# C copied to all partitions by DMA, a third of its products on GpSimd, packed first loads and new orders in a Mamba-and-experts kernel on 8 cores

## The chip, the cores and the metric

The kernel runs on one Trainium2 chip, the same program on all 8 cores, each core with one sequence of the batch of eight. No core waits for another. The metric is the time on the device in microseconds (us) of the slowest core.

## The reference

A sequence x (1024 tokens of 128) passes four blocks; each begins with a normalisation over the 128 features. What matters here is the first one, a selective state space layer with 256 channels and 16 states:

```python
dA = jnp.exp(delta[..., None] * A)
dBu = delta[..., None] * Bm[:, :, None, :] * u[..., None]

def step(state, inp):
    dA_t, dBu_t, c_t = inp
    state = state * dA_t + dBu_t
    y_t = jnp.einsum('bdn,bn->bd', state, c_t)
    return (state, y_t)
```

Here u is silu of a causal convolution of four taps, delta is a softplus of a projection of u, and Bm and Cm (16 values a token each) are projections of u. The output y + u * D is gated by silu(z), projected and added to x. The second block is a gated network with three hidden layers of 512, the third a linear recurrence in chunks of 16 tokens with sigmoid gates, the fourth a mixture of 8 experts of which a token uses two. Scales and shifts of blocks two to four and of the first normalisation come from a vector of the core ("modulation").

## The kernel before

All activations lie with the features on the partitions and the tokens along the free axis, so the scan over tokens is one instruction of VectorE per state and half of the channels. The tokens are cut into three chunks of 256, 512 and 256 (`CHUNKS`). For each chunk the kernel goes through 16 states; one state of one chunk is a **tick**, 48 in all, numbered g or k. A tick k is:

- GpSimd (L1013) makes the state input `state[k % 6] = du * b_sb`, both halves of the channels in one instruction, three ticks ahead. `b_sb` holds row n of B on all 128 partitions: SyncE's queue copies it there by DMA from a scratch in HBM (L523), six buffers deep. The first four are made by TensorE instead ("b_first"). Before it uses a state buffer again, GpSimd waits for the product that read it and saves the last column (L1005).
- ScalarE (L817) makes exp(delta * A) in PSUM, for each half.
- VectorE scans each half in place (L1127) and multiplies both by C (L1140) into `prod`, four buffers deep.
- C on all partitions is made by TensorE: a matmul (L606) with a selecting row spreads row n of C, kept as three bf16 parts (`bc3`), into the PSUM tile `c_all`. There is one such tile, so matmul g waits for product g - 1. The three parts of B and C are made once a chunk by ScalarE (bc_hi, bc_cast, bc_mid) and VectorE (bc_rest L1194, bc_cast L1198, bc_lo L1202).
- TensorE adds the products up in PSUM by transposing matmuls (L591).

Each engine runs its own list in order. The lists are written out by hand: `BEFORE` holds the steps that prepare a chunk (one place per chunk), `BEHIND` the steps of the other blocks (one place per rest r; `RESTS` cuts the tokens into four rests of 256, the first for chunk 0, two for chunk 1, the last for chunk 2). A place is a number in thirds of ticks: 3 * t + k is third k of tick t, and a step at 54.5 stands behind third 0 of tick 18. E is TensorE, S ScalarE, V VectorE, G GpSimd. The transposes of product k stand at 3 * (k + 2), VectorE's product k at 3 * (k + 1) + 2. The last tick of all ends at 152; steps at 153 and later stand behind it in the list. Steps of rest r need the y of their chunk, so none of r = 1 or 2 can run before the last product of chunk 1.

In the other blocks "gate" and "gated" are one matmul for each of four tiles, "hidden1" and "hidden2" four matmuls for each of four tiles, all with 256 tokens; "centre" and "spread" are the two halves of a normalisation, and "root" is its reciprocal root on GpSimd (L1041, L1043). Matmul results go through `BANKS` = 3 PSUM banks in turn while ticks run and through 6 behind them; a matmul waits until the reader three uses back is done.

In the setup SyncE's queue loads the constants, the first 256 tokens, W1, W2, the rest of x, the modulation weights and W3, in this order; ScalarE's queue loads the rows of the convolution, the vectors and the first two columns of the modulation weights. TensorE warms up (7 matmuls, L543), centres chunk 0 (L634), does two columns of modulation (L536) and then spreads the convolution rows (L549). VectorE waits for that modulation before it scales chunk 0; then TensorE transposes it (L642).

## Time and profile before

| | us |
|---|---|
| median of 3 runs (272.82 to 274.17) | 272.92 |
| the profiled execution | 274.68 |
| its span on the slowest core, 6 | 272.9 |
| spans of the eight cores | 268.0 to 272.9 |
| TensorE busy | 233.7 (86%) |
| VectorE busy | 187.1 (69%) |
| ScalarE busy | 173.7 (64%) |
| GpSimd busy | 117.7 (43%) |

The rows below are of core 6. PE is TensorE (PEld its weight loads), DVE VectorE, ACT ScalarE, POOL GpSimd, SPq SyncE's queue of DMA issues. Times are us from the first instruction, means of one instruction are ns. A matmul in float32 stands as two records. A group that is named by its first buffers can hold several shapes; where shapes are kept apart, 128x512 is both halves of 256 tokens and 128x1024 both halves of 512. Idle time of an engine is put down to what ended it.

### The profile page before, as it was taken

How to read it: one execution, taken by the hardware profiler on the slowest of the kernel's cores; microseconds unless marked ns; L12 is line 12 of the kernel's file. 1: busy time of each engine (PE TensorE's matmuls, PEld its weight loads, DVE VectorE, ACT ScalarE, POOL GpSimd, SP SyncE). 2: the span in 40 equal slices, each digit the busy share in tenths (PEclk: the TensorE clock that was granted, in tenths of full speed). 3: DMA queues.
4: the chain of work that ended last, by engine and by line, in shares of the span. 5: the costliest groups of instructions: out<-in, count | busy, mean ns of one | idle time of the engine just before them, and what ended most of it. 6: DMA issues, size and time to landing. Idle time of an engine off the chain costs nothing.

```text
span 272.9 us, 3959 instructions; the slowest of 8 cores (268.0 to 272.9 us)
## 1 busy us (share of the span) xinstructions
PE 233.7 (86%) x1156; PEld 182.7 (67%) x1156; DVE 187.1 (69%) x377; ACT 173.7 (64%) x387; POOL 117.7 (43%) x144
## 2 busy tenths in 40 slices
PE   6798999976359948997979779999999999897795
PEld 5385775454149836786858568788897888674564
DVE  0113767689999999899897989743063318677683
ACT  3016644998877897868877697983645765277250
POOL 1100586577992959996342766001023222241100
PEclk9999659997958995899998999999999999999799
DMA  7993327408232131411101100000000000000011
GB/s 120 323 322 135 79 32 78 46 5 204 68 92 62 57 101 41 56 42 58 38 25 55 40 1 2 0 0 2 0 0 0 1 4 0 1 2 0 1 38 41
DMA packets 8327, 14.84 MB, mean 54 GB/s; under 512 B 1089, under 2 KB 5601, under 8 KB 8178
## 3 DMA queue, kind: packets, MB, share of 16 engines
q1 hardware_dynamic: 8016, 14.41, 21.9%
q10 hardware_dynamic: 290, 0.17, 0.4%
q8 instruction: 10, 0.16, 0.3%
q14 instruction: 11, 0.09, 0.1%
HBM read 13.99 MB, written 0.59 MB: 53 GB/s over the span
## 4 chain that ended last, share of the span: by engine, by line
PE 52%; DVE 16%; ACT 13%; issue 8%; POOL 6%; DMA 3%; ACTq 1%; DVEq 0%; POOLq 0%
PE bank L626 16%; DVE state L1127 6%; PE bank L621 4%; DVE prod L1140 4%; PE da L626 4%; PE y L591 3%; PE bank L679 3%; ACT da L817 3%; ACT L789 3%; POOL state L1013 3%; PE bank L634 3%; DMA h<-in_wmod 3%; PE c_all L626 3%; PE c_all L606 2%; PE bank L687 2%
## 5 line engine op out<-in xcount | busy, mean ns | idle before, releaser
L1013 POOL TENSOR_TENSOR state<-du,b_sb 128x512 f32<-128x512 f32 (+1 forms) x48 | 78.3, 1638 | 26.2 <-ACT b_sb L892 21.3
L1127 DVE TENSOR_TENSOR_SCAN state<-da,carry,state 128x512 f32<-128x512 f32 (+1 forms) x64 | 62.5, 1004 | 5.4 <-ACT da L817 4.8
L817 ACT ACTIVATE da<-delta,neg_a 128x256 f32<-128x256 f32 (+1 forms) x96 | 51.5, 546 | 22.0 <-DVE state L1127 20.6
L1140 DVE TENSOR_TENSOR prod<-state,c_all 128x512 f32<-128x512 f32 (+1 forms) x48 | 40.5, 843 | 6.7 <-PE c_all L606 3.2
L591 PE MATMUL y<-C,prod 128*128 128x128 f32 x256 | 40.1, 295 | 0.0
L591 PEld LDWEIGHTS y<-C,prod 128*128 128x128 f32 x256 | 33.8, 154 | 4.7 <-issue 1.8
L606 PE MATMUL c_all<-bc,sel_c 96*128 96x256 bf16 (+1 forms) x48 | 15.9, 331 | 20.5 <-DVE prod L1140 20.5
L789 ACT ACT_TABLE_LOAD x24 | 30.8, 1283 | 2.5 <-issue 2.1
L1041 POOL TENSOR_SCALAR var<-var 128x2 f32<-128x2 f32 x20 | 4.7, 234 | 61.2 <-ACT xn L823 61.2
L626 PE MATMUL bank<-g,W 128*128 128x256 f32 x128 | 30.0, 382 | 1.1 <-ACT g L944 0.7
L626 PEld LDWEIGHTS bank<-g,W 128*128 128x128 f32 x128 | 23.7, 190 | 5.3 <-ACT g L944 1.3
L626 PE MATMUL bank<-h,W 128*128 128x256 f32 x112 | 26.5, 386 | 0.0
L606 PEld LDWEIGHTS c_all<-bc,sel_c 96*128 96x128 bf16 x48 | 4.7, 99 | 29.1 <-issue 28.6
L1127 DVE TENSOR_TENSOR_SCAN state<-da,state 128x256 f32<-128x256 f32 x32 | 20.5, 671 | 4.5 <-ACT da L817 2.4
L626 PEld LDWEIGHTS bank<-h,W 128*128 128x128 f32 x112 | 21.2, 195 | 2.9 <-ACT h L944 0.2
L621 PE MATMUL bank<-hc,W 128*128 128x256 f32 x66 | 19.3, 401 | 1.4 <-DVE h L1230 1.4
L679 PE MATMUL bank<-h,w_conv 128*128 128x256 f32 (+1 forms) x48 | 17.3, 498 | 0.0
L823 ACT ACTIVATE xn<-bank 128x128 f32<-128x128 f32 x30 | 8.0, 272 | 11.5 <-PE bank L634 11.4
L1043 POOL TENSOR_TENSOR rstd<-var,minus_half 128x2 f32<-128x2 f32 x20 | 14.5, 726 | 1.7
L1048 POOL TENSOR_TENSOR h<-h 128x256 f32<-128x256 f32 x4 | 3.9, 979 | 25.7 <-DVE h L1255 25.7
L952 ACT ACTIVATE g<-bank,V 128x256 f32<-128x256 f32 x26 | 11.6, 467 | 4.5 <-PE bank L626 3.9
L621 PEld LDWEIGHTS bank<-hc,W 128*128 128x128 f32 x66 | 11.5, 198 | 4.1 <-DVE h L1230 2.2
(214 smaller groups left out, 397.8 us busy)
## 6 DMA issues: line engine op xcount, KB each, us to landing
b_sb<-b_rows SPq DMA_DIRECT2D x16, 256.0 KB, 3.4
b_sb<-b_rows SPq DMA_DIRECT2D x28, 128.0 KB, 3.6
W<-in_w SPq DMA_DIRECT2D x1, 3524.0 KB, 21.4
W<-in_w SPq DMA_DIRECT2D x1, 736.0 KB, 8.1
h<-in_wmod SPq DMA_DIRECT2D x1, 640.0 KB, 10.8
out<-x_in SPq DMA_DIRECT2D x4, 128.0 KB, 1.8
x_in<-in_x SPq DMA_DIRECT2D x1, 384.0 KB, 9.5
W<-in_w SPq DMA_DIRECT2D x1, 256.0 KB, 6.8
```

Source lines behind the costliest of these rows:

```text
L591: last = nc.tensor.matmul(y_of(c, j, d), prod[:, k % PRODS, d, j * P:(j + 1) * P], ident, start=False, is_transpose=True, stop=(n == NS - ...
L606: nc.tensor.matmul(c_all[:, 0:T], sel_c[:, n:n + 1].to_broadcast([SPLIT * 2 * NS, P]), bc3[:, t0:t0 + T], start=True, stop=True).then_inc( ...
L621: filled(nc.tensor.matmul(take(pe, name)[0:m, 0:T], lhs, rhs, start=True, stop=True), name)
L626: last = nc.tensor.matmul(o[0:m, 0:T], lhs, rhs, start=(k == 0), stop=(k == len(pairs) - 1))
L679: last = nc.tensor.matmul(o[:, 0:T], w_conv[:, k, i * P:(i + 1) * P], h_at(t0, T, TAPS - 1 - k), start=(k == 0), stop=(k == TAPS - 1))
L789: nc.scalar.preload_act_table_set(name)
L817: nc.scalar.activation(da[d][:, 0:T], delta[:, d, t0:t0 + T], ACT.Exp, scale=neg_a[:, d * NS + n:d * NS + n + 1]).then_inc(s["da"], 1)
L952: nc.scalar.activation(own(dst, r)[:, i], o[:, 0:T], ACT.Identity if batched(r, kind) else func, scale=v(scale, i) if scale else 1.0).then ...
L1013: nc.gpsimd.tensor_tensor(state[:, k % RING, :, 0:T], du[:, :, t0:t0 + T], b_sb[:, k % SPREADS, None, 0:T].to_broadcast([P, ND, T]), ALU.m ...
L1043: nc.gpsimd.tensor_tensor(rstd[:, tiles], var[:, tiles], minus_half[:, tiles], ALU.pow).then_inc(sr["r_rstd"], 1)
L1127: nc.vector.tensor_tensor_scan(tile, da[d][:, 0:T], tile, carry[:, n, d:d + 1] if c else 0.0, ALU.mult, ALU.add).then_inc(s["state"], 1)
L1140: nc.vector.tensor_tensor(prod[:, k % PRODS, :, 0:T], state[:, k % RING, :, 0:T], c_all[:, None, 0:T].to_broadcast([P, ND, T]), ALU.mult). ...
```

## The change

- **C by DMA.** The scratch in HBM now holds the 32 rows of B and C in float32. SyncE's queue copies row n of C to all partitions, into `c_sb` in SBUF, four buffers deep; the copy for product k waits for product k - 4, and in the queue it stands before the copy of B for k + 3. The first two are made by TensorE ("c_first"), the tile `c_all`, its matmuls and the three-part copy of B and C are gone.
- **Products.** GpSimd makes products 2, 5, 8, ... 47 (`on_pool`), in its list behind the state input of k + 4; VectorE makes the other 32. Both read `state` and `c_sb`.
- **Loads.** Constants, vectors and the first 256 tokens are one load; the first two modulation columns come with W1; w_out and b_in move from W2 to the head of W3.
- **Setup.** VectorE begins with w_conv(0) and waits for the modulation only after the scaling. The rows of the convolution are spread in two parts, one before and one after the centring; 5 warm matmuls instead of 7 stand first, and 4 and 2 more stand later.
- **Banks.** The PSUM bank of `c_all` makes a fourth one.
- **Orders.** All places in `BEFORE` and `BEHIND` are new. On TensorE, the setup of chunk 1 up to its convolution now stands before the first transposes. Below are some of the lines that change; the four numbers are the places for r = 0 to 3.

```diff
-W1_PARTS = [("w_in", 2 * DI)]
-W2_PARTS = [("w_x", ND * DI), ("w_dt", ND * DI), ("w_bc", ND * 2 * NS), ("w_out", DI), ("b_in", P)]
-W3_PARTS = [("w1", HID), ("w2", HID), ("h1", NM * HID), ("h2", NM * HID), ("w3", NM * P),
+W1_PARTS = [("wmod0", 2 * P), ("w_in", 2 * DI)]
+W2_PARTS = [("w_x", ND * DI), ("w_dt", ND * DI), ("w_bc", ND * 2 * NS)]
+W3_PARTS = [("w_out", DI), ("b_in", P), ("w1", HID), ("w2", HID), ("h1", NM * HID), ("h2", NM * HID), ("w3", NM * P),
...
-C_PARTS = [("ident", P), ("centre", P), ("mean", 1), ("sel_c", NS), ("sel_g", EXPERTS), ("iota", EXPERTS)]
+C_PARTS = [("ident", P), ("centre", P), ("mean", 1), ("sel_g", EXPERTS), ("iota", EXPERTS)]
...
-PAIRED = [0] * NC
+C_SPREADS = 4
+POOL_EVERY = 3
+C_BEHIND = 3
 DBU_AHEAD, DA_AHEAD = 3, 1
-FIRST = 4
 STATES = 512 // CHUNKS[0][1]
-WARM = 7
+FIRST = 2 * STATES
+C_FIRST = STATES
+WARM, WARM_SCALE, WARM_DT = 5, 4, 2
 
...
-    ("V", ("gated", 3), (80.8, 154, 123.8, 170)), ("E", ("hidden1", 0), (82.333, 156, 124.833, 188)),
-    ("S", ("hidden1", 0), (80.75, 157, 128.333, 185)), ("E", ("hidden1", 1), (82.667, 157, 127.5, 191)),
-    ("S", ("hidden1", 1), (85.5, 160, 128.667, 189)), ("E", ("hidden1", 2), (83.333, 159, 130.667, 192)),
-    ("E", ("hidden2", 0), (91.5, 162, 142.25, 197)), ("S", ("hidden2", 0), (93.5, 165, 150.5, 194)),
-    ("E", ("hidden2", 1), (92.333, 166, 142.5, 200)), ("S", ("hidden2", 1), (93.75, 169, 153, 196)),
-    ("E", ("hidden2", 2), (92.667, 168, 142.75, 201)), ("S", ("hidden2", 2), (97.333, 171, 154, 198)),
-    ("E", ("spread", 2), (146.5, 185, 186, 215)), ("S", ("mod", 2), (155, 184, 183, 208)),
+    ("V", ("gated", 0), (81.2, 126.333, 153, 164)), ("E", ("gated", 1), (74.7, 128.286, 153, 186)),
+    ("V", ("gated", 1), (81.4, 126.5, 154, 165)), ("E", ("gated", 2), (74.8, 128.429, 156, 187)),
+    ("V", ("gated", 2), (81.6, 126.667, 155, 166)), ("E", ("gated", 3), (74.9, 128.571, 157, 188)),
+    ("V", ("gated", 3), (81.8, 126.833, 156, 167)), ("E", ("hidden1", 0), (83.2, 131.333, 163, 190)),
+    ("S", ("hidden1", 0), (85.5, 134.5, 166, 192)), ("E", ("hidden1", 1), (83.4, 131.667, 164, 192)),
+    ("S", ("hidden1", 1), (86.333, 137.5, 172, 194)), ("E", ("hidden1", 2), (83.6, 134.5, 166, 193)),
+    ("S", ("hidden1", 2), (86.667, 153, 173, 195)), ("E", ("hidden1", 3), (83.8, 137.333, 167, 195)),
+    ("E", ("hidden2", 0), (92.2, 154, 171, 197)), ("S", ("hidden2", 0), (92.5, 161, 179, 199)),
+    ("E", ("hidden2", 1), (92.4, 155, 174, 198)), ("S", ("hidden2", 1), (93.5, 162, 182, 201)),
+    ("E", ("hidden2", 2), (92.6, 158, 175, 202)), ("S", ("hidden2", 2), (96.5, 164, 183, 204)),
+    ("E", ("spread", 2), (161, 176, 204, 217)), ("S", ("mod", 2), (165, 180, 203, 214)),
+    ("E", "outw", (5.696, None, None)), ("V", "outw", (13.5, None, None)), ("E", ("b_first", 0), (5.478, None, None)),
...
+def on_pool(k):
+
+    return k % POOL_EVERY == POOL_EVERY - 1
+
+
+def pool_prods(k):
+
+    return (k + 1) // POOL_EVERY
...
-BANKS, TAIL_BANKS = 3, 6
+BANKS, TAIL_BANKS = 4, 6
...
+        def multiplied(eng, k):
+
+            if on_pool(k):
+                eng.wait_ge(s["prod_g"], pool_prods(k))
+            else:
+                eng.wait_ge(s["prod"], k + 1 - pool_prods(k))
+
+        def multiply(eng, k):
+
+            c, n, t0, T = tick_of(k)
+            if k < C_FIRST:
+                eng.wait_ge(s["c_first"], 1)
+            else:
+                eng.wait_ge(s[f"c_spread{k % C_SPREADS}"], 16 * ((k - C_FIRST) // C_SPREADS + 1))
+            eng.wait_ge(s["state"], ND * (k + 1))
+            if k >= PRODS:
+                eng.wait_ge(s["y_sum"], sums(k - PRODS))
+            return (prod[:, k % PRODS, :, 0:T], state[:, k % RING, :, 0:T],
+                    c_sb[:, k % C_SPREADS, None, 0:T].to_broadcast([P, ND, T]), ALU.mult)
+
...
-                sp.dma_start(C[:], consts).then_inc(ld["consts"], 16)
-                sp.dma_start(x_in[:, 0:n], x[:, 0:n]).then_inc(ld["x0"], 16)
+                sp.dma_start(HEAD[:, 0:HEAD_COLS], head).then_inc(ld["head"], 16)
                 sp.dma_start(W1[:], w1s).then_inc(ld["w1"], 16)
                 sp.dma_start(W2[:], w2s).then_inc(ld["w2"], 16)
-                sp.dma_start(x_in[:, n:L], x[:, n:L]).then_inc(ld["x1"], 16)
-                sp.dma_start(wm[:, 2 * P:], wmod[:, 2 * P:]).then_inc(ld["wmod1"], 16)
+                sp.dma_start(x_in[:, n:L], x).then_inc(ld["x1"], 16)
+                sp.dma_start(wm, wmod).then_inc(ld["wmod1"], 16)
                 sp.dma_start(W3[:], w3s).then_inc(ld["w3"], 16)
-                for k in range(FIRST, NS * NC):
+                def rows_out(c):
+                    t0, T = CHUNKS[c]
+                    sp.wait_ge(s["bc_f"], c + 1)
+                    sp.dma_start(scratch[:, t0:t0 + T], bc_f[0:2 * NS, t0:t0 + T]).then_inc(s["bc_out"], 16)
+                    sp.wait_ge(s["bc_out"], 16 * (c + 1))
+
+                def spread_b(k):
                     c, n, t0, T = tick_of(k)
-                    if n == (0 if c else FIRST):
-                        sp.wait_ge(s["bc_f"], c + 1)
-                        sp.dma_start(scratch[:, t0:t0 + T], bc_f[0:NS, t0:t0 + T]).then_inc(s["bc_out"], 16)
-                        sp.wait_ge(s["bc_out"], 16 * (c + 1))
                     if k >= SPREADS:
                         sp.wait_ge(s["dbu"], k - SPREADS + 1)
                     sp.dma_start(b_sb[:, k % SPREADS, 0:T], scratch[n:n + 1, t0:t0 + T].to_broadcast([P, T])).then_inc(
                         s[f"b_spread{k % SPREADS}"], 16)
+
+                def spread_c(k):
+                    c, n, t0, T = tick_of(k)
+                    if k >= C_SPREADS:
+                        multiplied(sp, k - C_SPREADS)
+                    sp.dma_start(c_sb[:, k % C_SPREADS, 0:T],
+                                 scratch[NS + n:NS + n + 1, t0:t0 + T].to_broadcast([P, T])).then_inc(
+                        s[f"c_spread{k % C_SPREADS}"], 16)
+
+                for k in range(FIRST, NS * NC + C_BEHIND):
+                    if k < NS * NC:
+                        c, n, t0, T = tick_of(k)
+                        if n == (0 if c else FIRST):
+                            rows_out(c)
+                    if k - C_BEHIND >= C_FIRST:
+                        spread_c(k - C_BEHIND)
+                    if k < NS * NC:
+                        spread_b(k)
...
-                    if third == 2 and 0 <= g < NS * NC:
-                        c, n, t0, T = tick_of(g)
-
-                        pe.wait_ge(s["sel_c"], 1)
-                        pe.wait_ge(s["bc"], c + 1)
-                        if g >= 1:
-                            pe.wait_ge(s["prod"], g)
-                        else:
-                            pe.wait_ge(s["dtx"], 1)
-                        nc.tensor.matmul(c_all[:, 0:T], sel_c[:, n:n + 1].to_broadcast([SPLIT * 2 * NS, P]),
-                                         bc3[:, t0:t0 + T], start=True, stop=True).then_inc(s["c_full"], 1)
-                    if third == 0 and 0 <= g - 3 < NS * NC and paired(g - 3) and (g - 3) % 2:
-                        if (g - 3) % NS == 1:
-                            start_sums((g - 3) // NS)
-                        pe.wait_ge(s["pair"], pairs(g - 3))
-                        transposes(g - 4)
-                    if third == 0 and 0 <= g - 2 < NS * NC and not paired(g - 2):
+                    if third == 0 and 0 <= g - 2 < NS * NC:
 
                         if (g - 2) % NS == 0:
                             start_sums((g - 2) // NS)
-                        pe.wait_ge(s["prod"], g - 1)
+                        multiplied(pe, g - 2)
                         transposes(g - 2)
...
-                pe.wait_ge(ld["consts"], 16)
+                pe.wait_ge(ld["rows"], 16)
+                spread_rows(0)
+                pe.wait_ge(ld["head"], 16)
                 for phase, c, st in plan["E"]:
                     {"tick": tick, "before": before, "behind": behind}[phase](c, st)
                     if (phase, c, st) == ("before", 0, "in_centre"):
-
+                        spread_rows(1)
                         pe.wait_ge(s["cond"], 1)
-                        pe.wait_ge(ld["wmod0"], 16)
+                        pe.wait_ge(ld["w1"], 16)
                         modulation(modp, 0, 2).then_inc(s["mod"], 1)
-                        prepare_conv()
+                        warm(WARM_SCALE)
+                    elif (phase, c, st) == ("before", 0, "in_spread"):
+                        warm(WARM_DT)
...
+                    if third == 2 and 0 <= g - 1 < NS * NC and on_pool(g - 1):
+                        nc.gpsimd.tensor_tensor(*multiply(pool, g - 1)).then_inc(s["prod_g"], 1)
...
-                    if third == 2 and 0 <= g - 1 < NS * NC:
-                        k = g - 1
-                        c, n, t0, T = tick_of(k)
-
-                        dve.wait_ge(s["state"], ND * g)
-                        dve.wait_ge(s["c_full"], k + 1)
-                        if k >= PRODS:
-                            if paired(k - PRODS) and k % 2:
-                                dve.wait_ge(s["pair"], pairs(k - PRODS))
-                            else:
-                                dve.wait_ge(s["y_sum"], sums(k - PRODS))
-                        nc.vector.tensor_tensor(prod[:, k % PRODS, :, 0:T], state[:, k % RING, :, 0:T],
-                                                c_all[:, None, 0:T].to_broadcast([P, ND, T]), ALU.mult).then_inc(
-                            s["prod"], 1)
+                    if third == 2 and 0 <= g - 1 < NS * NC and not on_pool(g - 1):
+                        nc.vector.tensor_tensor(*multiply(dve, g - 1)).then_inc(s["prod"], 1)
...
-                prepare_first()
+                prepare_conv(0)
                 for phase, c, st in plan["V"]:
                     {"tick": tick, "before": before, "behind": behind}[phase](c, st)
                     if (phase, c, st) == ("before", 0, "in_scale"):
-                        prepare_conv(0)
+                        prepare_mod()
                         prepare_conv(1)
```

## Rows read from the trace of the kernel before

**Rows 1.** Busy time by stretch: from:to and length, then busy us (count) per engine, clock, DMA.

```profile
0.00:29.00 29.00, 23.21 (x79) 16.61 (x80) 5.92 (x14) 8.67 (x20) 2.88 (x13) 1.00 0.74 213
29.00:75.70 46.70, 36.77 (x159) 24.12 (x158) 37.77 (x73) 34.25 (x71) 33.83 (x38) 0.84 0.43 74
75.70:139.10 63.40, 53.87 (x284) 44.52 (x284) 60.35 (x59) 49.37 (x86) 45.88 (x43) 0.85 0.24 60
139.10:183.80 44.70, 39.14 (x231) 32.60 (x232) 35.86 (x60) 37.33 (x82) 18.63 (x22) 0.96 0.06 17
183.80:272.90 89.10, 80.69 (x407) 64.90 (x405) 47.19 (x173) 44.05 (x130) 16.44 (x30) 0.98 0.02 7
```

**Rows 2.** The same view, VectorE's products (L1140) alone.

```profile
29.00:75.70 46.70, 10.64 (x16) 0.84 0.43 74
75.70:139.10 63.40, 19.13 (x16) 0.85 0.24 60
139.10:183.80 44.70, 10.69 (x16) 0.96 0.06 17
```

**Rows 3.** Groups of instructions (first row: page): count, busy us, mean ns, idle before, releaser.

```profile
L606 PE MATMUL c_all<-bc,sel_c 96*128 96x256 bf16 (+1 forms) x48 | 15.9, 331 | 20.5 <-DVE prod L1140 20.5
...
L1013 POOL TENSOR_TENSOR state<-du,b_sb 128x512 f32<-128x512 f32 x32 | 40.6, 1277 | 24.9 <-ACT b_sb L892 21.3 <-DVE prod L1140 2.3
...
L1013 POOL TENSOR_TENSOR state<-du,b_sb 128x1024 f32<-128x1024 f32 x16 | 37.7, 2358 | 1.3
...
L1127 DVE TENSOR_TENSOR_SCAN state<-da,carry,state 128x512 f32<-128x512 f32 x32 | 39.5, 1268 | 1.7 <-ACT da L817 1.1 <-POOL state L1013 0.3
...
L1140 DVE TENSOR_TENSOR prod<-state,c_all 128x512 f32<-128x512 f32 x32 | 21.3, 666 | 6.7 <-PE c_all L606 3.2 <-issue 2.2 <-DVE state L1127 1.1
...
L1140 DVE TENSOR_TENSOR prod<-state,c_all 128x1024 f32<-128x1024 f32 x16 | 19.1, 1196 | 0.0
...
L1005 POOL COPY carry<-state 128x2 f32<-128x2 f32 x32 | 6.5, 202 | 14.1 <-DVE prod L1140 14.1
...
L1043 POOL TENSOR_TENSOR rstd<-var,minus_half 128x2 f32<-128x2 f32 x20 | 14.5, 726 | 1.7
```

**Rows 4.** Timeline (start, us, engine, line): the old copy's steps beside GpSimd.

```profile
29.84 0.73 DVE L1198 CAST bc_m<-xc 32x256 bf16<-32x256 f32 x1
...
31.12 0.42 DVE L1202 TENSOR_TENSOR bc<-xc,bc_m 32x256 bf16<-32x256 f32 x1 [0.55 <-ACT bc L906]
...
69.71 2.35 POOL L1013 TENSOR_TENSOR state<-du,b_sb 128x1024 f32<-128x1024 f32 x1
...
71.57 1.04 DVE L1202 TENSOR_TENSOR bc<-xc,bc_m 32x512 bf16<-32x512 f32 x1
...
72.01 0.65 POOL L1005 COPY carry<-state 128x2 f32<-128x2 f32 x1
...
135.61 1.27 POOL L1013 TENSOR_TENSOR state<-du,b_sb 128x512 f32<-128x512 f32 x1
...
135.97 1.19 DVE L1202 TENSOR_TENSOR bc<-xc,bc_m 32x256 bf16<-32x256 f32 x1
```

**Rows 5.** Timeline: TensorE in the setup, GpSimd's third state input.

```profile
8.81 0.98 PE L536 MATMUL da<-cond,h 128*128 128x1 f32 x4 [2.66 <-DMA h<-in_wmod]
...
9.73 3.77 PE L549 MATMUL y<-prod,ones 1*128 1x512 f32 x4
...
13.43 0.69 PE L642 MATMUL bank<-C,xc 128*128 128x128 f32 x2
...
34.94 5.14 POOL L1013 TENSOR_TENSOR state<-du,b_sb 128x512 f32<-128x512 f32 x4 [1.31 <-ACT b_sb L892]
```

**Rows 6.** Chain that ended last, in order of time: one hidden step.

```profile
171.90 1.73 PE bank L626 x8
```

**Rows 7.** DMA queues and issues, 36 to 50 us, then queue of 60 to 75 us.

```profile
q1 hardware_dynamic: 1027, 0.94, 62.9%
...
b_sb<-b_rows SPq DMA_DIRECT2D x8, 128.0 KB, 4.6
...
q1 hardware_dynamic: 1007, 1.84, 51.1%
```

155 lines of the change are left out of this document (62 added, 93 removed), and 131 rows, old and new, of tables (BEFORE, BEHIND).

## The prediction

> **What bounds the kernel now.** I first cut the span at the moments that the design sets: the first scan (29.0 us), the end of the last product of each of the three chunks (75.7, 139.1 and 183.8), and the end. The view of busy time by stretch, with these cuts [rows 1], and the same view for the products alone, 16 in each stretch [rows 2], show four different regimes. From 29.0 to 75.7 (chunk 0) nothing is full. From 75.7 to 139.1 (chunk 1) VectorE is busy 60.35 of 63.4 us, so VectorE sets the pace. From 139.1 to 183.8 (chunk 2) TensorE, ScalarE and VectorE are all busy for 36 to 39 of 44.7 us. From 183.8 on TensorE is busy 80.69 of 89.1 us: this tail is TensorE's. TensorE runs its list in order, so what stands in its list behind the last tick can't begin before about 183.8. The end is therefore: last product, plus the tail. GpSimd is busy 33.8 of 46.7 and 45.9 of 63.4 us in the first two of these, which looks like room; whether it is room is the question of this case.
>
> **What is taken away.** TensorE loses 48 matmuls into c_all, 15.9 us busy, in front of which it sat idle for 20.5 us waiting for a product [rows 3]. The idle time doesn't go: the transposes of product k wait for the same product, one place further down the list. The 16 of chunk 2, at most 16 x 0.331 = 5.3 us, leave a stretch where TensorE counts; the others leave stretches where it has spare time. VectorE loses 16 products: 11 of 512 elements at 0.666 and 5 of 1024 at 1.196 us, in all 13.3 us [rows 3], and the making of the three-part copy of B and C, of which the two longest pieces are 1.19 and 1.04 us [rows 4]. ScalarE loses eight copies of 32 rows, beside other work in its list: nothing.
>
> **Setup.** The transposes of the first normalised chunk start on TensorE at 13.43, behind four records of row-spreading matmuls (3.77 us from 9.73), themselves behind the modulation matmuls, which waited for their weights until 8.81 [rows 5]. The change spreads the rows earlier, and VectorE no longer waits for the modulation before it scales. The new first step of VectorE is the product w_conv(0), which needs the packed weights. If these land at 8.7 as before, then 0.7 for w_conv and 0.4 for the scaling (shapes of 512 and 256 elements, as the products) put the transposes at 9.9: 3.5 us sooner. If they land 1.2 sooner, as the same bytes in fewer pieces may, it is 4.7. I take 4. The six warm matmuls stand in waits. The preparation of w_out now waits for the large load W3; its place is late in the setup, and I put nothing down for it. So the third state input, which GpSimd started at 34.94 [rows 5], starts at about 31.
>
> **GpSimd's part, and the port.** GpSimd gets 11 products of 512 and 5 of 1024 elements, the same form as its state inputs: 1.277 and 2.358 us each [rows 3], 25.8 us. That alone would fit. But the copy of C moves from PSUM to SBUF, so each of VectorE's 32 remaining products reads two tensors of SBUF. The kernel has one such instruction beside GpSimd's work, the subtraction bc_lo. With GpSimd idle, its form with 256 elements took 0.42 us. Started at 135.97 inside a GpSimd multiply that ran until 136.88, it took 1.19 us: it ended 0.3 us after GpSimd did. The form with 512 elements, started at 71.57, ended 0.55 us after GpSimd's multiply (69.71 to 72.06), and in that time GpSimd's carry copy took 0.65 us instead of 0.20 [rows 3, 4]. So each of the two held up the other completely. VectorE's products with c_all in PSUM, which lie beside the same multiplies, show nothing of this: their means are 0.666 and 1.196 us [rows 3]. The section "Who interferes with whom" of the page "SBUF — State Buffer" of the Trainium skill says that a VectorE instruction with two SBUF inputs shares a read port with GpSimd instructions that read SBUF, and that the later of the two is blocked until the earlier ends. By that rule and by these rows the same sum follows.
>
> **Sum for chunks 0 and 1.** What must pass the port one after the other, from GpSimd's third state input (31.0) to the one for the last state of chunk 1: inputs 14 x 1.277 + 16 x 2.358 = 55.6; GpSimd's products up to there 5 x 1.277 + 4 x 2.358 = 15.8; carry copies 26 x 0.202 = 5.3; delta and du of chunk 1 and delta of chunk 2, the same form, 2 x 2.36 + 1.28 = 6.0; three roots 3 x 0.726 = 2.2; VectorE's products 11 x 0.666 + 9 x 1.196 = 18.1, less some 0.15 each that a blocked instruction still overlaps (it ran 0.27 after the release where 0.42 is its length), 15.1. Together 100.0 [rows 3, 4]. So that input is ready at 131.0 at the earliest, and with its two scans (1.268 each) and product (1.7 with a wait) chunk 1 ends at 135.2. This needs a port that is never idle. The other bound is VectorE's own. In chunk 0, 46.7 - 3.3 (five products) - 0.7 (the cast of the old copy [rows 4]) + 11 waits of half a GpSimd multiply (0.64 each, 7.0) = 49.7, from 25.0: 74.7. By the port alone, chunk 0 ends at 72.4 (the same sum up to there, 41.4). I take 73.5. In chunk 1, 63.4 - 5 x 1.196 - 1.2 + 11 x 1.18 = 69.2, which gives 142.7. Between 135.2 and 142.7 I take 139.5, for neither can be full all the time when they wait for each other. Before it was 139.1: the port takes back all that setup and products give.
>
> **Chunk 2.** VectorE's bound: 44.7 - 6 x 0.666 + 10 x 0.64 = 47.1. The port's: inputs 16 x 1.277, products 2.36 + 6 x 1.277, carries 1.2, du 1.3, five roots 3.7, VectorE's ten products 5.2, in all 41.9. TensorE has less to do here (c_all, and 6.5 us of steps that the new order puts behind the last tick). I take 44.0: the last product ends at 183.5 (before 183.8).
>
> **The tail.** Steps of TensorE at places from 153 on lie behind the last tick. The new order takes five steps of r = 1 out of the tail (gated 3, and hidden1 0 to 3), and puts in ten of r = 2 (gated 1 to 3, hidden1 0 to 3, hidden2 0 to 2) and spread 2 of r = 0. A hidden step (four matmuls, eight records) is 1.73 us on the chain [rows 6], a gated step a quarter, 0.43. Out: 0.43 + 4 x 1.73 = 7.4. In: 3 x 0.43 + 7 x 1.73 + 0.43 = 13.8. The tail has 6.4 us more of TensorE's work. Of its 8.4 us of idle time (89.1 - 80.7) the new work can fill some, at most 4: I take 1.5, hence 94.0, with 91.5 and 95.5 as ends. The fourth bank lets TensorE run further ahead of its readers; this is in that 1.5.
>
> **Result.** 183.5 + 94.0 = 277.5 us of span. The profiled execution took 274.68 for a span of 272.9, so 1.8 lies around it, and it is 1.76 above the median of the runs shown, 272.92. The two cancel: median 277.5, 1.7% slower. To be faster, the last product must end before 272.9 - 94.0 = 178.9.
>
> **Rivals.** *The port is well filled (faster).* If GpSimd is always supplied, the floors hold: 135.2, then 41.9 more, 177.1, and a tail of 93: 270. For it: inputs are made three ticks ahead, which absorbs small delays of VectorE. Against it: GpSimd was idle for over a quarter of the first two stretches, and a product of its own now stands in its list behind the scan it needs. It decides from 178.9 on. Chance 0.24.
>
> *Nothing contends (faster).* If the products are not held up, chunk 0 ends at 25.0 + 46.7 - 4.0 - 4 (early ticks freed from TensorE) = 63.7, chunk 1 56.2 later, chunk 2 40.7 later, 160.6; with the tail 254.6. The four rows against it agree with each other to 0.1 us. Chance 0.05.
>
> *The copies come late (slower).* Copies double: in chunk 0, 26 more or less at once where there were 12, each of 128 KB, and the issue of C for product k waits for product k - 4, with the next B behind it in the same queue. From 36 to 50 us the copies kept the DMA engines busy 62.9% for 0.94 MB; from 60 to 75 us 51.1% for 1.84 MB [rows 7]. At the first rate 3.4 MB fill the engines for 32 us, within the 50 us that chunk 0 has, so on the average they fit; but with 4.6 us to landing already at that load against about four ticks (7 to 9 us) of lead, the lead can be used up. If chunks 0 and 2 get 3 us longer each, it is 283 to 284. Chance 0.14. That the copies aren't ready at all when the change means them to be (C of products 13 to 15 stands behind the write-out of the next chunk's rows) is the same case.
>
> *It evens out.* Between these lies no change, 271.6 to 274.3, with chance 0.12; the forecast, 274.3 to 281, has 0.45.
>
> **Chances and range.** A measurement of this kernel can tell about 0.5% from no change. Faster by more: 0.24 + 0.05 = 0.29. Within: 0.12. Slower: 0.45 + 0.14 = 0.59. Both signs hold much, so: the forecast's own range is 274.3 to 281; the range for 8 in 10 is 267.5 to 284, leaving out the case without contention and the worst of the late copies.
>
> **What would show it.** VectorE's products: mean over 0.9 (512 elements) and over 1.7 us (1024), with shortest ones at 0.67 and 1.2; GpSimd's inputs longer than 1.277 and 2.358. If both stay at the old values, the port step is wrong. Setup: the transposes of chunk 0 at 9 to 10 us, GpSimd's third input near 31. Ends of the chunks' products at 73.5, 139.5 and 183.5; the tail 94. If GpSimd is idle for over a fifth of chunk 1 and VectorE busy as before, the floors don't bind. If products wait for C, it is the DMA case. What would make it all wrong most easily is the size of the waits: I took half a multiply, and two engines that fall in step could wait almost nothing or almost all of it.

## The result and the profile after

| | us |
|---|---|
| before, median of 4 runs beside the changed kernel (272.82 to 274.49) | 273.55 |
| changed, median of 4 runs | 305.36 |
| ratio | 1.1138 (95% interval 1.1062 to 1.1214) |
| its profiled execution, and its span (slowest core, 0) | 305.84, 304.1 |

Some executions of one and the same kernel take some per cent longer, with a lower granted clock on one half of the chip, so the ratios here and below compare only executions without that.

The change costs 11%. The forecast was 277.5, its range ended at 284. Of the 31.2 us by which the span grew, 11.1 lie in chunk 0, 2.7 in chunk 1, 7.0 in chunk 2 and 10.4 in the tail.

Busy time by stretch, columns as in [rows 1], cut at the same moments: first scan, last product of each chunk, end.

```profile
0.00:29.00 29.00, 26.94 (x105) 20.40 (x106) 7.47 (x19) 10.33 (x29) 4.55 (x15) 0.90 0.79 217
29.00:86.80 57.80, 37.26 (x124) 23.69 (x123) 38.04 (x62) 35.62 (x64) 43.11 (x40) 0.65 0.52 90
86.80:152.90 66.10, 56.63 (x260) 48.29 (x261) 58.23 (x50) 48.49 (x81) 62.93 (x45) 0.72 0.53 113
152.90:204.60 51.70, 38.82 (x193) 33.31 (x192) 33.11 (x54) 28.56 (x70) 30.98 (x32) 0.74 0.78 66
204.60:304.10 99.50, 88.45 (x443) 72.35 (x441) 47.34 (x173) 51.80 (x142) 16.36 (x31) 0.97 0.02 6
```

Read the lengths first: 57.8, 66.1, 51.7 and 99.5 where [rows 1] have 46.7, 63.4, 44.7 and 89.1. Then the last two columns: in chunk 2 the DMA engines are busy 78% of the time and move 66 GB/s (before: 6% and 17 GB/s). No compute engine is full in chunks 0 and 2; in chunk 1 GpSimd is busy 62.93 of 66.1 us. TensorE's mean granted clock fell to 0.65, 0.72 and 0.74 in the three chunks, in which TensorE stood waiting for products; in the tail, where it is busy 88.45 of 99.5 us, it is 0.97 again. How much of the loss is the clock was not separated: in this execution the core with 0.809 over its span took 304.1 us, the one with 0.879 took 296.9.

The groups that answer to [rows 3], in the same form (count, busy us, mean ns, idle before, releaser).

```profile
L1034 POOL TENSOR_TENSOR state<-du,b_sb 128x512 f32<-128x512 f32 x32 | 41.7, 1310 | 45.9 <-DMA b_sb<-bc_rows 27.3 <-DVE du L1195 16.6 <-ACT b_sb L923 1.3
...
L1150 DVE TENSOR_TENSOR prod<-state,c_sb 128x1024 f32<-128x1024 f32 x11 | 21.9, 1994 | 0.2
...
L1150 DVE TENSOR_TENSOR prod<-state,c_sb 128x512 f32<-128x512 f32 x21 | 17.7, 844 | 10.3 <-DMA c_sb<-bc_rows 7.1 <-PE y L628 1.7 <-ACT c_sb L928 1.5
...
L1016 POOL TENSOR_TENSOR prod<-state,c_sb 128x512 f32<-128x512 f32 x11 | 17.0, 1544 | 4.3 <-DVE state L1147 4.0 <-issue 0.3
...
L1026 POOL COPY carry<-state 128x2 f32<-128x2 f32 x32 | 14.8, 463 | 0.0
```

GpSimd's state inputs waited 27.3 us for copies of B; before, no such wait was among the causes. VectorE's products have become 0.84 and 1.99 us long (0.67 and 1.20 before), and the little carry copies of GpSimd 0.46 (0.20). So both suspects of the forecast left a trace: the copies and the port. Two pieces of the timeline around 97 us (start, us, engine, line) show the port:

```profile
97.53 2.35 POOL L1016 TENSOR_TENSOR prod<-state,c_sb 128x1024 f32<-128x1024 f32 x1
97.63 3.32 DVE L1150 TENSOR_TENSOR prod<-state,c_sb 128x1024 f32<-128x1024 f32 x1
99.81 1.19 POOL L1026 COPY carry<-state 128x2 f32<-128x2 f32 x1
```

VectorE's product began 0.10 us after GpSimd's and ended 1.07 us after GpSimd's end: nearly its whole length (1.20) came afterwards. The carry copy behind it ended with it. The rule of the Trainium skill that the forecast cited ("SBUF — State Buffer", section "Who interferes with whom"), that the later of two such instructions is blocked until the earlier ends, agrees.

The DMA issues on the page of the changed kernel (count, KB each, median us from issue to landing), and its queue over the span:

```profile
q1 hardware_dynamic: 14544, 22.76, 42.3%
...
b_sb<-bc_rows SPq DMA_DIRECT2D x16, 256.0 KB, 7.0
c_sb<-bc_rows SPq DMA_DIRECT2D x16, 256.0 KB, 6.3
c_sb<-bc_rows SPq DMA_DIRECT2D x30, 128.0 KB, 7.0
...
b_sb<-bc_rows SPq DMA_DIRECT2D x28, 128.0 KB, 8.4
```

On the page of the kernel before, the copies of B landed in 3.4 (256 KB) and 3.6 us (128 KB).

### The profile page after: what moved, and what is told of

Same layout as the page of the kernel before. It is cut to its first block, busy times and chain, and to the rows that moved or that the text cites. A ratio compares the mean times of both kernels' runs of the same rounds, so it can differ in the third digit from the quotient of the medians.

```text
span 304.1 us, 3861 instructions; the slowest of 8 cores (296.9 to 304.1 us)
## 1 busy us (share of the span) xinstructions
PE 248.1 (82%) x1120; PEld 198.0 (65%) x1120; DVE 184.2 (61%) x353; ACT 174.8 (57%) x383; POOL 157.9 (52%) x160
## 3 DMA queue, kind: packets, MB, share of 16 engines
q1 hardware_dynamic: 14544, 22.76, 42.3%
## 4 chain that ended last, share of the span: by engine, by line
PE 26%; DMA 10%; POOL 6%; DVE 5%; ACT 3%; issue 2%; SPq 0%; POOLq 0%; DVEq 0%; ACTq 0%
PE bank L647 12%; DMA b_sb<-bc_rows 10%; PE bank L642 5%; PE da L647 4%; POOL prod L1016 3%; POOL state L1034 2%; PE da L655 1%; PE y L628 1%; DVE qs L1264 1%; PE da L642 1%; PE bank L655 1%; ACT g L968 1%; POOL h L1069 1%; PE bank L663 1%; ACT g L976 1%
## 5 line engine op out<-in xcount | busy, mean ns | idle before, releaser
L628 PE MATMUL y<-HEAD,prod 128*128 128x128 f32 x256 | 45.3, 339 | 34.8 <-POOL prod L1016 33.9
L628 PEld LDWEIGHTS y<-HEAD,prod 128*128 128x128 f32 x256 | 39.2, 176 | 41.2 <-POOL prod L1016 36.3
L1150 DVE TENSOR_TENSOR prod<-state,c_sb 128x512 f32<-128x512 f32 (+1 forms) x32 | 39.7, 1239 | 10.5 <-DMA c_sb<-bc_rows 7.1
L647 PE MATMUL bank<-h,W 128*128 128x256 f32 x136 | 35.5, 419 | 0.0
L1016 POOL TENSOR_TENSOR prod<-state,c_sb 128x512 f32<-128x512 f32 (+1 forms) x16 | 30.7, 1920 | 4.3 <-DVE state L1147 4.0
L647 PEld LDWEIGHTS bank<-h,W 128*128 128x128 f32 x136 | 28.4, 214 | 4.5
L1147 DVE TENSOR_TENSOR_SCAN state<-da,state 128x256 f32<-128x256 f32 x32 | 20.7, 678 | 11.7 <-ACT da L848 8.4
L642 PE MATMUL bank<-hc,W 128*128 128x256 f32 x88 | 26.1, 435 | 2.1 <-issue 1.5
L642 PEld LDWEIGHTS bank<-hc,W 128*128 128x128 f32 x88 | 17.6, 216 | 6.8 <-issue 2.9
L976 ACT ACTIVATE g<-bank,HEAD 128x256 f32<-128x256 f32 x30 | 13.6, 471 | 10.5 <-PE bank L647 8.5
L1154 DVE TENSOR_TENSOR xc<-bank,rstd 128x256 f32<-128x256 f32 x14 | 5.8, 417 | 15.5 <-POOL rstd L1064 15.4
## 6 DMA issues: line engine op xcount, KB each, us to landing
h<-in_wmod SPq DMA_DIRECT2D x1, 640.0 KB, 11.1
```

What stands on the lines that cost most here:

```text
L628: last = nc.tensor.matmul(y_of(c, j, d), prod[:, k % PRODS, d, j * P:(j + 1) * P], ident, start=False, is_transpose=True, stop=(n == NS - ...
L642: filled(nc.tensor.matmul(take(pe, name)[0:m, 0:T], lhs, rhs, start=True, stop=True), name)
L647: last = nc.tensor.matmul(o[0:m, 0:T], lhs, rhs, start=(k == 0), stop=(k == len(pairs) - 1))
L976: nc.scalar.activation(own(dst, r)[:, i], o[:, 0:T], ACT.Identity if batched(r, kind) else func, scale=v(scale, i) if scale else 1.0).then ...
L1016: nc.gpsimd.tensor_tensor(*multiply(pool, g - 1)).then_inc(s["prod_g"], 1)
L1147: nc.vector.tensor_tensor_scan(tile, da[d][:, 0:T], tile, carry[:, n, d:d + 1] if c else 0.0, ALU.mult, ALU.add).then_inc(s["state"], 1)
```

## The experiments

Two theories at the start. **Copies**: the copies land too late, and GpSimd and VectorE wait for them. **Port**: the mutual blocking is what costs most, and the waits for copies are where the time would have gone anyway. The edits are to the changed kernel unless it says otherwise. First, one part away or alone at a time.

**Copies of C to 16 partitions.**

```diff
-                    sp.dma_start(c_sb[:, k % C_SPREADS, 0:T],
+                    sp.dma_start(c_sb[0:16, k % C_SPREADS, 0:T],
```

> The changed kernel, but each copy of C goes to 16 partitions instead of 128 (the other 112 hold a constant, so the products are of other numbers): all waits and the order stay, seven eighths of C's traffic is gone. If late copies set the pace (each copy took 7 to 9 us to land where it took 3.6 before), B lands in 3 to 5 us again, GpSimd stops waiting for it, chunk 0 ends some 9 us and chunk 2 some 7 us sooner, and the kernel takes 286 to 291. If the port between VectorE and GpSimd is the cause, nothing on it changes: within 3 us of 305.

Measured 286.6 us (285.7 to 288.3). The last product ended at 179.4 to 182.2 on the eight cores, near the forecast's 183.5, and the waits for B fell from 27.3 to 3.7 us. Only seven eighths of what the copies of C write were taken away (the products read a constant in the rest), so by this run the copies cost some 19 of the 32 us. A second pair on one chip, further down, gives 15.

**The kernel before, with copies of C that nobody reads.**

```diff
+                    if k >= 5:
+                        idle_copy(k - 3)     # waits for product k - 7, two buffers
```

> The kernel before, plus the copies of C: the scratch holds 32 rows, and SyncE's queue copies C's rows to all partitions (two buffers, each copy gated by product k - 4 as in the change); nothing reads them. If the copies slow each other and B, the ends of chunks 0 and 2 move by 5 to 10 us each and the kernel takes 283 to 292. If the port or GpSimd's products are the cause, the copies alone cost at most 2 us: 273 to 276.

Measured 292.9 in the execution that compares with 272.6 for the kernel before beside it (two more took 293.9 and 305.2), just over the expected 283 to 292. GpSimd's waits for B are 42.1 us in the first form alone, and B lands in 8.2 and 7.2 us instead of 3.4 and 3.6. So the copies are late without any port conflict and without any of the other edits. How much of the 20 us is theirs alone this run doesn't say: each copy of C here also waits until the copy two before it has landed, which the change does not ask for, and SyncE's queue, in which the copies of B stand too, spent 89.3 us in such waits.

**All 48 products on VectorE.**

```diff
-    return k % POOL_EVERY == POOL_EVERY - 1
+    return False
```

> The changed kernel with all 48 products on VectorE (its step gated_y of the last rest moved two places down, behind the last product). If the trouble is that GpSimd's products stand in its list behind a state input that waits for its copy, TensorE's waits for them (34 us) go, and the kernel takes 290 to 295. If late copies set the pace, whoever multiplies, it takes 299 to 306. If the port is the cause, GpSimd has 31 us less on it, VectorE 16 more blocked products: 295 to 300.

Measured 299.4 (299.3 to 299.5), 6 us faster than the change. That lies in the ranges of late copies and of the port alike, so it doesn't decide between them; it says that, while copies are late, giving a third of the products to GpSimd is a loss.

**The old places of all steps.**

```diff
-BEFORE = [ ... new places ... ]        +BEFORE = [ ... places before the change ... ]
-BEHIND = [ ... new places ... ]        +BEHIND = [ ... places before the change ... ]
```

> The changed kernel with the places of the kernel before (those of the removed steps left out, c_first put at 1.95 on TensorE and 2.6 on ScalarE). If the new order costs its share by the 6.4 us of TensorE's steps that it puts in the tail, the tail is 90 to 93 us instead of 99.5 and the kernel takes 297 to 300. If the order is no cause, the last product comes as much later as the tail is shorter: 303 to 308.

Measured 314.9 (312.6 to 317.2), a miss. The tail is indeed shorter (90 to 94), but chunk 1 takes 79 to 83 us instead of 66. The new places belong to this division of the work. A second form, the old places with the narrow copies of C, says whether that holds without late copies too:

> The kernel with copies of C to 16 partitions (the products use a constant for C), and with the old places of all steps of the setup and of the blocks behind. Against the 286.6 of the same kernel with the new places it says what the new orders are worth without late copies. Theory that the old places made chunk 1 long (about 82 us) only together with late copies: chunk 1 is 63 to 70 us, the last product ends at 180 to 187, the tail is 90 to 94, in all 272 to 280, so that the new orders are themselves a cost of 7 us or more. Rival, that the old places are bad for a GpSimd that also makes products, whatever the copies do: chunk 1 stays over 75 us, and the time is 292 to 300.

Ratio 1.087 (1.0823 to 1.0917), 297.4 us at its base; the narrow copies with the new places have 1.0479 (further down). The rival is hit: chunk 1 stays at 79 to 82 us. The new orders are worth 11 us in this division of the work, though they make the tail longer.

**Setup alone, in the kernel before** (packed loads, the rows spread in two parts, the new warm matmuls; C still by TensorE, old orders of the rest).

```diff
-                sp.dma_start(C[:], consts).then_inc(ld["consts"], 16)
-                sp.dma_start(x_in[:, 0:n], x[:, 0:n]).then_inc(ld["x0"], 16)
+                sp.dma_start(HEAD[:, 0:HEAD_COLS], head).then_inc(ld["head"], 16)
...
+                pe.wait_ge(ld["rows"], 16)
+                spread_rows(0)
                 pe.wait_ge(ld["head"], 16)
```

> The kernel before with only the setup of the change: one packed first load, two modulation columns with W1, convolution rows spread early, VectorE's w_conv(0) first, 5 + 4 + 2 warm matmuls. Orders, C by TensorE, products all on VectorE stay. If the setup step of the prediction is right, GpSimd's third state input starts 3.5 to 4.7 us sooner, and as nothing else in the chain changes the kernel takes 268.5 to 270 us (before 272.9). If the early ticks are held by TensorE's modulation and weights in any case, it is 271.5 to 273.

Measured 270.6, ratio 0.9865 (0.9817 to 0.9913): the one version here that is faster than both kernels. In us that is just above the expected 268.5 to 270, but the kernel before took 274.7 beside it. GpSimd's third state input began at 31.71, 3.2 us sooner, where 3.5 to 4.7 were expected.

**The fourth bank and the port.** The narrow kernel with three banks, and the same kernel with VectorE's C read from PSUM, so that its products have one input in SBUF.

```diff
-BANKS, TAIL_BANKS = 4, 6
+BANKS, TAIL_BANKS = 3, 6
```

> c_narrow (copies of C to 16 partitions, a constant in the rest) with three banks while ticks run, as before the change; the fourth bank is left unused. It is the partner of narrow_psum. If the fourth bank matters, it takes over 3 us longer than c_narrow (285 to 287 us); else within 2 us.

Measured 295.7, ratio 1.0762 (1.0692 to 1.0831), 8 to 9 us more than with four banks.

```diff
+            c_from = c_sb[:, k % C_SPREADS, None, 0:T] if on_pool(k) else c_ps[:, None, 0:T]
```

> narrow_banks3, but VectorE's products read their second operand from a PSUM tile that TensorE fills with a constant once (so these products are of other numbers); all waits stay, GpSimd's products still read SBUF. If the port between VectorE and GpSimd matters, VectorE's products go back to 0.67 and 1.20 us and GpSimd's inputs to 1.28 and 2.36, chunk 1 takes 56 to 60 us instead of 64, chunk 0 some 3 us less, and the kernel is 8 to 15 us faster than narrow_banks3. If GpSimd's own load or the order sets the pace, it is at most 3 us faster.

Measured 286.8 in the one execution that compares with 294.6 and 296.8: about 9 us, where 8 to 15 were expected; the other took 292.2. The size rests on this one execution. Chunk 1 did not become as short as expected (56 to 60): on the six cores of the profile with a clock near 0.9 it took 63.8 to 65.6 us, with C in SBUF 67.1 to 68.8 on all eight. The groups of this kernel:

```profile
L1155 DVE TENSOR_TENSOR prod<-state,c_ps 128x512 f32<-128x512 f32 x21 | 14.0, 665 | 4.7 <-PE y L630 2.4 <-ACT c_sb L932 2.3
L1155 DVE TENSOR_TENSOR prod<-state,c_ps 128x1024 f32<-128x1024 f32 x11 | 13.2, 1197 | 0.0
...
L1031 POOL COPY carry<-state 128x2 f32<-128x2 f32 x32 | 6.0, 187 | 1.5 <-DVE prod L1155 1.5
```

And of the one with C in SBUF:

```profile
L1152 DVE TENSOR_TENSOR prod<-state,c_sb 128x1024 f32<-128x1024 f32 x11 | 19.5, 1770 | 0.0
L1152 DVE TENSOR_TENSOR prod<-state,c_sb 128x512 f32<-128x512 f32 x21 | 19.4, 926 | 2.3 <-ACT c_sb L929 2.3
...
L1028 POOL COPY carry<-state 128x2 f32<-128x2 f32 x32 | 12.4, 387 | 0.0
```

With C in PSUM the products are back at 0.665 and 1.197 us [rows 3], and the carry copies at 0.187, beside the same work of GpSimd. The port is real: 11.7 us of VectorE's time, 6.4 of GpSimd's carry copies and 7.5 more of its inputs and products, of which about 9 us reach the end.

**Why are the copies late?** Four tries: from another memory, with less in them, and from another queue.

```diff
-scratch[NS + n:NS + n + 1, t0:t0 + T].to_broadcast([P, T])
+bc_f[NS + n:NS + n + 1, None, t0:t0 + T].to_broadcast([1, P, T])
```

> The changed kernel whose copies of B and C read their row from SBUF (from the tile bc_f, one partition) instead of from HBM; the write-out to HBM is gone. If what slows the copies is that 128 reads go to one row of HBM, in all cores at once, copies land in 3 to 5 us and the kernel takes 283 to 290 us. If it is the number of packets or of bytes written, the copies still take 7 to 9 us and the kernel 300 to 306. A third case is that reading one partition is slower still: over 310.

Measured 433.2, ratio 1.576: much worse. Read from one partition of SBUF, the copies land in 9.2 to 16.5 us.

```diff
-                    sp.dma_start(c_sb[:, k % C_SPREADS, 0:T],
+                    sp.dma_start(c_sb[:, k % C_SPREADS, 0:T // 8],      (and T // 2)
```

> Each copy of C goes to all 128 partitions, but only an eighth of its columns (the products use a constant for the other columns of C, so the output is not the reference's). The number of pieces that each copy is cut into stays that of the changed kernel, its bytes are an eighth, as in the kernel with copies to 16 partitions, which took 286.6. If what delays the copies is the number of bytes: 285 to 290. If it is the number of pieces, each with a price of its own: 300 to 307, as the changed kernel, and the mean time to landing of the copies of B stays near 7 to 8 us. If both count: between these.

> Each copy of C goes to all 128 partitions with half its columns (the products use a constant for the other half of C). Bytes theory: about midway between 286.6 and 305.4, 292 to 299. Pieces theory: 300 to 307, no different from the kernel with an eighth of the columns. If the first is hit in both, the price is of bytes; if the kernel with an eighth is fast and this one is as slow as the changed kernel, a threshold was passed between them.

Measured 296.7, ratio 1.084 (1.0803 to 1.0877), and 299.8, ratio 1.0947 (1.0901 to 1.0994). Neither theory is hit alone: of the 19 us, a kernel with an eighth of C's bytes gives back 9. The page of the first has the surprise:

```profile
q1 hardware_dynamic: 14544, 15.65, 22.2%
...
b_sb<-bc_rows SPq DMA_DIRECT2D x16, 256.0 KB, 7.5
...
b_sb<-bc_rows SPq DMA_DIRECT2D x28, 128.0 KB, 7.4
...
c_sb<-bc_rows SPq DMA_DIRECT2D x16, 32.0 KB, 7.3
...
c_sb<-bc_rows SPq DMA_DIRECT2D x30, 16.0 KB, 6.8
```

A copy of 16 KB to 128 partitions takes 6.8 us (2.5 when the same 16 KB go to 16 partitions), and the copies of B are as slow as ever, while the engines are busy only 22.2%, no more than with the narrow copies (21.3%, B in 3.8 and 4.2 us). So it isn't a question of filled engines.

```diff
-                    if k - C_BEHIND >= C_FIRST:
-                        spread_c(k - C_BEHIND)                 # SyncE
+                    if third == 1 and C_FIRST <= g + 2 < NS * NC:
+                        spread_c(g + 2)                        # ScalarE's list
```

> The changed kernel with the copies of C issued by ScalarE instead of SyncE, in a queue of their own, one tick later than before in the order of the work; the same bytes and the same pieces, of both B and C. Theory 1, the pieces of C hold up the copies of B because they stand in one queue: the copies of B land in 4 to 5 us instead of 7 to 8, those of C in 4 to 6, and the time is 288 to 297. Theory 2, the 16 engines or the memory behind them are what both share: the copies land in 7 to 9 us as in the changed kernel, and the time is 303 to 310, for the copies of C now start later than they did.

Measured 306.1, ratio 1.117 (1.102 to 1.132); B lands in 6.3 and 9.0 us. Theory 2 is hit: a queue of its own doesn't help.

**Larger pieces, more room, or another place?** The rows of a chunk are now written side by side into the scratch (32 rows of 1 KB right behind each other, where before a row began every 4 KB), and in chunks 0 and 2 a buffer holds two states. Beside it, on the same chip, the narrow and the changed kernel again.

```diff
-        scratch = nc.dram_tensor("bc_rows", (2 * NS, L), F32).ap()
+        scratch = nc.dram_tensor("bc_rows", (1, 2 * NS * L), F32).ap()
...
+            width = T * len(states_of(unit(k)))                # two states in chunks 0 and 2
+            a = 2 * NS * t0 + (first + n) * T
+            return scratch[0:1, a:a + width].to_broadcast([P, width]), width
```

> The changed kernel with the rows of two states of 256 tokens copied at once, in chunks 0 and 2: their rows stand side by side in the scratch in HBM, so that a copy still has 128 pieces, but twice as large (2 KB), and there are half as many copies. The bytes are the same. A buffer then holds two states, so copies can also start earlier. If each piece has a price of its own, chunks 0 and 2 lose most of what they gained in length: chunk 0 ends at 75 to 80 instead of 82 to 87, chunk 2 takes 42 to 47 instead of 51.7, in all 288 to 297. If the bytes are what counts, or the start of the copies after the rows are written: 301 to 306.

> The kernel with copies of C to 16 partitions once more (the products use a constant for C), beside the changed kernel on the same chip. The first time half of its cores were at a granted clock of 0.83 and ended at 283 to 284, the others at 0.91 to 0.93 and ended at 277 to 279. If that belongs to the kernel: 285 to 289 again, and the copies of C cost 17 to 20. If it belonged to that chip: 279 to 284 here, and they cost 21 to 26.

> The changed kernel itself, beside the two others: 303 to 308, as before; the difference to each of them is what their edit is worth.

Measured 284.5, ratio 1.0389 (1.0343 to 1.0436); 287.4, ratio 1.0479 (1.0421 to 1.0538); 302.5, ratio 1.1021 (1.0965 to 1.1077). The narrow kernel again had about half of its cores at a granted clock near 0.83, so that isn't a matter of one chip; but here the copies of C cost 15 us (302.5 less 287.4), not the expected 17 to 20. The paired kernel moves the same 22.76 MB as the change and is 18 us faster, more than either theory gave it; its C lands in 3.7 us, its B in 4.9. "Fewer, larger pieces" was the theory. To test it, the same kernel with two copies of 1 KB pieces again instead of one of 2 KB:

```diff
-            return scratch[0:1, a:a + width].to_broadcast([P, width]), width
+            for j in range(len(states_of(unit(k)))):
+                a = 2 * NS * t0 + (first + n + j) * T
+                eng.dma_start(tile[:, slot, j * T:(j + 1) * T], scratch[0:1, a:a + T].to_broadcast([P, T]))
```

> The kernel with paired rows, with the same buffers and the same moments from which the two states of a buffer may be copied, but again with two copies of 128 pieces of 1 KB for them instead of one copy of 128 pieces of 2 KB. It separates the two things that pairing changed. If the number of pieces is what counts: 296 to 304, with 6 to 8 us to landing. If it was the earlier start that helped: 284 to 290.

Measured 281.7, ratio 1.0285 (1.0229 to 1.0340), again below both expected ranges. The theory of pieces falls: the number of pieces, their size and their bytes are those of the changed kernel, and it is over 20 us faster. I took the deeper buffers for the cause, and tried those of C alone, with the scratch as the change has it:

```diff
-c_sb[:, k % C_SPREADS, None, 0:T]                 # and: waits for product k - 4
+c_sb[:, unit(k) % C_SPREADS, None, half(k):half(k) + T]   # waits for the products of unit u - 4
```

> The changed kernel with one thing different: in chunks 0 and 2 a buffer of C holds two states, so that a copy of C waits for a product eight or nine places back instead of four. B's buffers, the scratch, the sizes of the copies and their order in SyncE's queue are those of the changed kernel. Theory: the copies of C that stand in the queue ahead of those of B, and wait for a late product, are what makes the copies of B start too late (3 ticks ahead instead of 6); without that wait the lead is back: chunk 0 ends at 74 to 78, chunk 2 takes 41 to 46, in all 281 to 290, and GpSimd's waits for B fall from 27 to 30 us to under 8. Rival: B's own buffers are too few at this load, or the place of the rows in the scratch mattered (both differed in the two kernels before): 295 to 303.

Measured 303.4, ratio 1.1077 (1.1052 to 1.1101). This falls too. What is left apart from B's buffers is where the rows lie in HBM, and the same stretch of 14 us from the first copies on tells that from the buffers. The DMA view of 24 to 38 us, first of the changed kernel:

```profile
q1 hardware_dynamic: 820, 0.76, 49.0%
...
b_sb<-bc_rows SPq DMA_DIRECT2D x5, 128.0 KB, 5.5
c_sb<-bc_rows SPq DMA_DIRECT2D x4, 128.0 KB, 6.4
```

of the one with C's buffers deeper and the old scratch:

```profile
q1 hardware_dynamic: 822, 0.76, 50.4%
...
b_sb<-bc_rows SPq DMA_DIRECT2D x7, 128.0 KB, 11.9
c_sb<-bc_rows SPq DMA_DIRECT2D x7, 128.0 KB, 11.8
```

and of the one with both deeper and the rows side by side:

```profile
q1 hardware_dynamic: 2114, 1.92, 50.3%
...
b_sb<-bc_rows SPq DMA_DIRECT2D x10, 128.0 KB, 5.5
c_sb<-bc_rows SPq DMA_DIRECT2D x8, 128.0 KB, 5.5
```

The DMA share is about half in all three. With the old scratch 0.76 MB go through, whether 9 or 14 copies were asked for; with the rows side by side it is 1.92 MB. Other traces agree for the same 14 us: 0.71 to 0.80 MB in the changed kernel run again, with all products on VectorE, with the old places and with C in ScalarE's queue, but 2.24 and 1.87 MB in the two kernels with paired rows. Asking for more copies of C did not bring more through, so the place of the rows is the likeliest cause. It is argued, not shown: B's buffers were deeper in the three fast kernels too, and the place wasn't run by itself, with the change's own buffers. How the 21 us divide between place and room stays open, and so does why the place matters.

The share also gives a mean time that a piece of 1 KB was in hand: 0.490 x 16 x 14 us / 820 = 134 ns with the old scratch, 53 ns with the rows side by side. It is not a fixed price. The changed kernel has 84 ns from 50 to 64 us, the last one 74 ns from 36 to 50, and in the kernel before the share passes 100% for 4 us (from 44 and from 64 us), so the times of pieces overlap.

**GpSimd's products, once the copies are in time.** The paired kernel with all products on VectorE:

```diff
-    return k % POOL_EVERY == POOL_EVERY - 1
+    return False
```

> The kernel with paired rows and with all 48 products on VectorE, GpSimd making none. It says what GpSimd's products are worth once the copies are not late. Of the forecast's pricing: VectorE's products with two inputs in SBUF wait for GpSimd's state inputs, so 16 more of them make chunk 1 longer by 5 x 1.9 less the waits that GpSimd's products cause; GpSimd's products are then worth 4 to 10 us: 288 to 294. If they are worth nothing, because each waits for VectorE and stands behind the scan in the list, 280 to 285.

Measured 283.4, ratio 1.0338 (1.0288 to 1.0387), against 284.5 and 1.0389 (1.0343 to 1.0436). GpSimd's sixteen products are worth nothing. As in the first run of this kind, the step gated_y of the last rest stands two places further down.

## Why the prediction was wrong

I check its steps against the changed kernel, and, for what the engines do without late copies, against the kernel with the rows side by side, two states in a buffer and 1 KB pieces (281.7 us). Its core 0 has:

```profile
29.00:74.30 45.30, 29.23 (x119) 18.35 (x117) 38.82 (x57) 34.97 (x63) 44.18 (x40) 0.84 0.56 122
74.30:138.40 64.10, 50.18 (x256) 42.85 (x256) 58.11 (x50) 51.22 (x83) 61.26 (x43) 0.85 0.54 112
138.40:180.60 42.20, 35.73 (x205) 31.79 (x206) 32.20 (x52) 27.79 (x70) 32.69 (x34) 0.89 0.30 76
180.60:278.10 97.50, 86.49 (x432) 70.67 (x430) 47.29 (x173) 50.05 (x141) 16.32 (x30) 0.96 0.02 6
```

- **Copies: this step failed.** The forecast put the copies' cost at nothing, as their average rate fitted, and priced the rival "the copies come late" at 3 us each for chunks 0 and 2. By the narrow copies they cost 15 to 19 us; with the rows side by side and more room 20 to 23 come back (ratios of 1.1021 and 1.1138 for the changed kernel against 1.0285). The rival had the mechanism, a lead that is used up by the time to landing: copies of B of 128 KB landed in 8.4 us instead of 3.6, and GpSimd waited 27.3 us for them. It had 3 us for each of the two chunks; they grew by 11.1 and 7.0. The average did fit, for the DMA share was 52% in chunk 0. What failed was the step from "they fit" to "they are in time" at twice the demand. [Rows 7] had a hint of it: at 62.9% busy for 0.94 MB a piece was in hand for 0.629 x 16 x 14 us / 1027 = 137 ns, where the same kernel has 66 ns from 24 to 38 us. And hardly more went through when twice as much was asked for: 0.76, 0.85 and 1.05 MB in the 14 us from 24, 36 and 50 us of the changed kernel. Why landing takes longer stays open.
- **Setup: right at its end, off in the middle.** GpSimd's third input began at 31.48, against the forecast's 31. The transposes began at 11.29 instead of 9.9. Alone it is worth 3.7 us (4 forecast).
- **The port: there, but smaller than the sum had it.** Means of over 0.9 and over 1.7 us were forecast for the products. The large ones hit it with 1.99; the small ones, with 0.84, missed it narrowly, and are 0.89 and 1.86 with copies in time. The sum for VectorE took waits of 0.64 and 1.18 us a product; by these means they are 0.2 and 0.7 to 0.8. Chunk 1 was forecast to take 66.0 and took 66.1, GpSimd busy in 95% of it, and without late copies chunks 0 and 1 end at 74.3 and 138.4 (73.5 and 139.5 forecast). That this fits so well is in part luck: the port taken away shortens chunk 1 by about 3 us, to 63.8 to 65.6, not to the 56.2 of the case without contention. What else holds chunk 1 at that length, with GpSimd busy for 54 us of it and VectorE for 50, is open.
- **Chunk 2: 2 us too long.** 44.0 forecast, 42.2 when copies are in time, 51.7 in the changed kernel, where GpSimd waits 15.6 us for B in it.
- **The tail: 3.5 us too short even without late copies.** Forecast 94.0 = 89.1 + 6.4 of work - 1.5 of idle time filled. Measured 97.5: TensorE's busy time rose by 86.49 - 80.69 = 5.8, as counted, but its idle time rose from 8.4 to 11.0 instead of falling. In the changed kernel the tail is 99.5, with 88.45 busy and 11.05 idle. The step "I take 1.5" failed in its sign. Most of the added idle time is in waits for the recurrence (lines below): 0.61 and 3.41 us, in the kernel with copies in time 4.0 together, in the kernel before one of 1.72.
- **What was priced too low, or not at all.** The fourth bank got a part of that 1.5 and is worth 8 to 9 us; of the new orders only the steps moved into the tail were counted, while in sum they are worth 11 us to this division of the work. Neither shows as an error, since the sum was built up from the engines' loads. With copies in time the slowest core has a span of 279.2 us, forecast 277.5, but two errors cancel in it: its last product ended at 181.6 instead of 183.5, its tail took 97.6 instead of 94.0.

TensorE's waits for the recurrence, first two of the changed kernel, then the one of the kernel before (start, us; in brackets the idle time):

```profile
255.75 0.70 PE L642 MATMUL bank<-h,W 128*128 128x256 f32 x2 [0.61 <-DVE h L1270]
...
280.46 1.22 PE L642 MATMUL bank<-h,W 128*128 128x256 f32 x2 [3.41 <-DVE h L1270]
```

```profile
253.44 0.70 PE L621 MATMUL bank<-h,W 128*128 128x256 f32 x2 [1.72 <-DVE h L1278]
```

Even with copies in time the change loses, 2.9% by the kernel above: what it takes off TensorE, 48 matmuls of which two thirds stood in spare time, isn't worth a port conflict and a longer tail.

## What to carry to other kernels

That a stream of copies fits on the average doesn't show that each copy is in time. Before a kernel doubles such a stream, compare the time to landing in its busiest stretch with the lead that the buffers give, and allow for it to double: here it went from 3.6 to 8.4 us. If it is too long, the rows that are read together laid side by side, with room for more copies, is the first thing to try; only both together were run here. Moving an operand from PSUM to SBUF to free TensorE can make VectorE and GpSimd wait for each other; then work handed to GpSimd can be worth nothing: a third of the products on it gave 284.5 us, none 283.4. Where several edits come together, time the small one alone: the setup gave 1.3% and was buried under the rest. And a stretch whose length comes out as forecast isn't yet explained: chunk 1 fitted to 0.1 us, and with the port, its supposed bound, taken away it became only about 3 us shorter.
